# Attention maxima from the high parts of q and k alone, two pieces at a time in the two row halves of TensorE

### What is the reference?

```python
q = query.reshape(B, S, NUM_HEADS, HEAD_DIM).transpose(0, 2, 1, 3)
...
scores = jnp.einsum('bhqd,bhkd->bhqk', q, kj) * SCALE
causal = j0 + k_off > q_idx
scores = jnp.where(causal[None, None], -jnp.inf, scores)
chunk_max = scores.max(axis=-1, keepdims=True)
...
x = _layernorm(x + _L0_attn_ref(x, ...), axis=-1)
x = _layernorm(x + _L0_xattn_ref(x, ctx_2048, ctx_2048), axis=-1)
x = _layernorm(x + _L0_ffn_ref(x, ...), axis=-1)
```

### What does the change do?

Each maxima matmul takes 64 rows: q's high part against k's high part; q's low part is left out of the maxima. Twelve pieces become six pairs. The first of a pair uses rows 0 to 63 and the first bank, the second rows 64 to 127 and the second bank. For that q's high part is loaded into the lower half of `q_shift`, which is also its place for the scores, so the row of maxima moves to row 63 and `q_shift` has four buffers in place of two. TensorE issues a pair in every second third, the order of the pieces is new, and the transpose stands ahead of a scores piece. The buffers for the feed-forward stage's first rows give way, and that stage loads its first tile itself.

```diff
-        q_shift = c.sb("at_q_shift", [P, 2, S], F32R)
+        q_shift = c.sb("at_q_shift", [P, AHEAD, S], F32R)
...
-        order = ((7, 0), (7, 1), (1, 0), (6, 0), (6, 1), (0, 0), (5, 0), (5, 1), (4, 1), (4, 0), (3, 0), (2, 0))
+        order = ((5, 1), (4, 0), (3, 0), (6, 1), (7, 0), (7, 1), (6, 0), (5, 0), (1, 0), (0, 0), (4, 1), (2, 0))
...
+                    sp.dma_start(q_shift[DH:P, a, :].bitcast(F32), q_hi_d[rows, :]).then_inc(q_loaded[a], 16)
...
-                    sp.dma_start(q_shift[0:DH, u, :].bitcast(F32), q_hi_d[rows, :]).then_inc(rest_loaded[u], 16)
-                    sp.dma_start(k_rest[0:DH, u, :].bitcast(F32), k_lo_d[rows, :]).then_inc(rest_loaded[u], 16)
+                    sp.dma_start(k_rest[DH:P, u, :].bitcast(F32), k_lo_d[rows, :]).then_inc(rest_loaded[u], 16)
...
-                        if n == HEADS - 2:
-                            first_rows_ahead()
...
-                def maxima(h, slot):
+                def maxima(h, pair):
...
-                    pe.wait_ge(m_read, n * M_SLOTS + slot + 1)
-                    if slot == 2 * EACH + 2 and not (h is first_head or h is second_head):
+                    pe.wait_ge(m_read, n * M_SLOTS + pair * 2 + 2)
+                    if pair == 4 and not (h is first_head or h is second_head):
                         pe.wait_ge(o_final, n - 1)
-                    out = ps_m[(u * M_SLOTS + slot) % 2]
-                    mm = pe.matmul(out[:, 0:last - first], q_split[:, a, i * P:(i + 1) * P],
-                                   k_twice[:, a, first:last], start=True, stop=True)
-                    mm.then_inc(m_ready, 1)
+                    for half, q in enumerate((q_split, q_shift)):
+                        i, _, first, last = m_pieces[pair * 2 + half]
+                        rows = slice(half * DH, (half + 1) * DH)
+                        pe.matmul(ps_m[half][:, 0:last - first], q[rows, a, i * P:(i + 1) * P],
+                                  k_twice[rows, a, first:last], start=True, stop=True).then_inc(m_ready, 1)
...
                         for x in range(EACH):
-                            if soon:
-                                maxima(soon, (p + 2) % STEPS * EACH + x)
+                            third = ((p + 2) % STEPS) * EACH + x
+                            late_pair = p == 2 and x == 0
+                            if late_pair and after:
+                                transposed_maxima(after)
+                            if soon and third % 2 == 0 and not late_pair:
+                                maxima(soon, third // 2)
                             scores(h, p, x)
-                            if p == 2 and x == 0 and after:
-                                transposed_maxima(after)
+                            if soon and late_pair:
+                                maxima(soon, 0)
                             mask_scores(h, p, x)
...
                     if shared:
-                        dve.wait_ge(m_read, (n + 3) * M_SLOTS + 2 * EACH + 3)
+                        dve.wait_ge(m_read, (n + 3) * M_SLOTS + 2 * EACH + 4)
...
+                    both(after, 3)
+                    if before2:
+                        normalise(before2, after is not None)
+                    if before:
+                        sum_parts(before, 0)
+                    both(after, 4)
+                    both(after, 5)
                     if after:
                         join_maxima(after)
                         shift_row(after)
...
+                    both(after2, 0)
                     if before:
+                        sum_parts(before, 1)
+                    both(after2, 1)
+                    if before:
+                        sum_parts(before, 2)
                         sum_parts(before, 3)
...
+                    both(after2, 2)
...
+                load(first_tile)
                 sp.dma_start(w2[:, :, :].rearrange("p k d -> p (k d)"), w2_t.to_broadcast([P, K * D])
```

More of the change, by code:

```diff
@@ L814, in stage_attention @@
         S_SLOTS = STEPS * EACH
-        CONSTS = 9
+        CONSTS = 8
         def head(i, k):
@@ L859, in load_shift @@
                     sp.wait_ge(m_read, (n + 1) * M_SLOTS + 2)
-                    sp.dma_start(q_shift[DH:DH + 1, u, :].bitcast(F32).rearrange("p (t s) -> p t s", t=TPB),
+                    sp.dma_start(q_shift[DH - 1:DH, a, :].bitcast(F32).rearrange("p (t s) -> p t s", t=TPB),
                                  minus_max[:, u, :].bitcast(F32)).then_inc(shift_loaded[u], 16)
@@ L882, in load_ahead @@
                                      ).then_inc(loaded, 16)
[L884 to L890, removed]
                 def period(h, before2, before, after, after2, after3):
@@ L970, in _ @@
             def _(pe):
-                def maxima(h, slot):
+                def maxima(h, pair):
                     n, a, u, turn4, _ = h
-                    i, _, first, last = m_pieces[slot]
-                    if slot == 0:
-                        pe.wait_ge(q_loaded[a], turn4 * 32 + 32)
+                    if pair == 0:
+                        pe.wait_ge(q_loaded[a], turn4 * 48 + 48)
                         pe.wait_ge(k_loaded[a], turn4 * 32 + 32)
-                    pe.wait_ge(m_read, n * M_SLOTS + slot + 1)
-                    if slot == 2 * EACH + 2 and not (h is first_head or h is second_head):
+                    pe.wait_ge(m_read, n * M_SLOTS + pair * 2 + 2)
+                    if pair == 4 and not (h is first_head or h is second_head):
                         pe.wait_ge(o_final, n - 1)
-                    out = ps_m[(u * M_SLOTS + slot) % 2]
-                    mm = pe.matmul(out[:, 0:last - first], q_split[:, a, i * P:(i + 1) * P],
-                                   k_twice[:, a, first:last], start=True, stop=True)
-                    mm.then_inc(m_ready, 1)
+                    for half, q in enumerate((q_split, q_shift)):
[3 more added lines that the diff above has]
+                                  k_twice[rows, a, first:last], start=True, stop=True).then_inc(m_ready, 1)
                 def transposed_maxima(h):
                     n, a, u, _, _ = h
-                    slot = M_SLOTS - 1
                     pe.wait_ge(m_done, n + 1)
-                    pe.wait_ge(m_read, n * M_SLOTS + slot + 1)
-                    pe.transpose(ps_m[(u * M_SLOTS + slot) % 2][0:TPB, 0:P], mx[:, u, :], ident[:, :]
+                    pe.transpose(ps_m[0][0:TPB, 0:P], mx[:, u, :], ident[:, :]
                                  ).then_inc(t_ready, 1)
@@ L1002, in scores @@
                     if slot == 0:
-                        pe.wait_ge(rest_loaded[u], turn2 * 32 + 32)
+                        pe.wait_ge(rest_loaded[u], turn2 * 16 + 16)
                         pe.wait_ge(shift_loaded[u], turn2 * 16 + 16)
-                    mm = pe.matmul(out, k_rest[:, u, keys], q_shift[:, u, first:last], start=False, stop=part > 0)
+                    mm = pe.matmul(out, k_rest[:, u, keys], q_shift[:, a, first:last], start=False, stop=part > 0)
                     if part > 0:
@@ L1056, in _ @@
                 pe.wait_ge(consts, CONSTS)
-                for slot in range(len(m_pieces)):
-                    maxima(first_head, slot)
+                for pair in range(STEPS * EACH // 2):
+                    maxima(first_head, pair)
                 transposed_maxima(first_head)
-                for slot in range(2 * EACH):
-                    maxima(second_head, slot)
+                for pair in range(EACH):
+                    maxima(second_head, pair)
                 heads(pe, period)
@@ L1075, in maxima @@
                     width = min(last, (i + 1) * P) - first
-                    found = ps_m[(u * M_SLOTS + slot) % 2][:, 0:width]
+                    found = ps_m[slot % 2][:, 0:width]
                     if last > i * P:
@@ L1095, in shift_row @@
                         dve.wait_ge(shift_loaded[u], turn2 * 16)
-                    dve.tensor_scalar(minus_max[:, u, :], ps_m[(u * M_SLOTS + M_SLOTS - 1) % 2][0:TPB, 0:P],
+                    dve.tensor_scalar(minus_max[:, u, :], ps_m[0][0:TPB, 0:P],
                                       -1.0, SHIFT, ALU.mult, ALU.add).then_inc(m_read, 1)
@@ L1113, in normalise @@
                     n, _, u, _, turn2 = h
-                    inverse = ps_m[(3 - u) * M_SLOTS % 2][:, 0:TPB].unsqueeze(2)
+                    inverse = ps_m[0][:, 0:TPB].unsqueeze(2)
                     if shared:
-                        dve.wait_ge(m_read, (n + 3) * M_SLOTS + 2 * EACH + 3)
+                        dve.wait_ge(m_read, (n + 3) * M_SLOTS + 2 * EACH + 4)
                     dve.wait_ge(o_copied, n * OBANKS + 2 * OBANKS)
@@ L1122, in normalise, with both @@
                                       ALU.mult).then_inc(o_final, 1)
+                def both(h, pair):
+                    if h:
+                        maxima(h, pair * 2)
+                        maxima(h, pair * 2 + 1)
                 def period(h, before2, before, after, after2, after3):
```

(27 more changed lines are left out.)

### Where does the old version spend its time?

The page is one execution under the profiler, slowest core; times in us unless marked ns, Lnnn a source line. Parts: engine busy times, 40 slices in busy tenths (PEclk is TensorE's granted clock), DMA queues, the critical chain, the costliest instruction groups (busy, mean ns, idle before and its releaser), DMA issues. The chain is left out here.

```text
span 3296.4 us, 56890 instructions
## 1 busy us (share of the span) xinstructions
PE 3109.4 (94%) x18944; PEld 2580.5 (78%) x18944; DVE 1972.2 (60%) x3804; ACT 1095.4 (33%) x1697; POOL 1373.9 (42%) x685
## 2 busy tenths in 40 slices
PE   6999999994999999999599999999987999999997
PEld 4888888884888888888477777777776888888886
DVE  4555555554333333333477777777764888888887
ACT  3322222223122122122277777777761000000000
POOL 2654555451232232232277777777762222222221
PEclk9999999996999999999799999999998999999998
DMA  6665555554333333332566666666675111112111
GB/s 215 220 217 207 199 201 204 205 186 153 115 121 110 120 121 114 123 118 89 138 170 169 171 168 166 163 169 170 171 222 216 70 65 64 70 59 75 58 70 38
DMA packets 261911, 469.69 MB, mean 142 GB/s; under 512 B 84048, under 2 KB 150224, under 8 KB 261584
## 3 DMA queue, kind: packets, MB, share of 16 engines
q1 hardware_dynamic: 185632, 400.17, 39.5%
q10 hardware_dynamic: 71600, 51.91, 4.7%
q0 software_dynamic: 4608, 16.78, 1.3%
HBM read 308.75 MB, written 159.78 MB: 142 GB/s over the span
## 5 line engine op out<-in xcount | busy, mean ns | idle before, releaser
L952 POOL TENSOR_TENSOR at_w_lo<-at_w_full,at_w_hi 128x1152 f16<-128x1152 f32 x256 | 610.9, 2386 | 283.7 <-ACT at_w_hi L937 282.2
L933 ACT ACTIVATE at_w_full<-at_ps_s 128x512 f32<-128x512 f32 (+3 forms) x768 | 364.8, 486 | 251.3 <-PE at_ps_s L1012 170.8
L1034 PE MATMUL at_ps_o<-at_v_parts,at_w_hi 128*128 128x195 bf16 x2304 | 410.0, 248 | 0.0
L1032 PE MATMUL at_ps_o<-at_v_parts,at_w_lo 128*128 128x130 bf16 x2304 | 391.8, 223 | 1.4 <-POOL at_w_lo L952 1.4
L982 PE MATMUL at_ps_m<-at_k_twice,at_q_split 128*128 128x512 f32 (+2 forms) x768 | 332.6, 435 | 36.0 <-DMA at_k_twice<-k_hi_d 21.9
L1080 DVE CUSTOM_DVE_ANT_0 at_masked<-at_ps_m,at_mask_q 128x384 bf16<-128x384 f32 (+3 forms) x512 | 267.5, 523 | 129.8 <-PE at_ps_m L982 92.5
L71 PE MATMUL pr_ps_q<-pr_xt_hi,pr_w_hi 128*128 128x256 f32 x1024 | 294.3, 287 | 28.4 <-DVE pr_w_lo L718 28.4
L1427 DVE SCALAR_TENSOR_TENSOR ff_vx<-ff_h_x,ff_w 128x1024 bf16<-128x1024 f32 x256 | 315.5, 1232 | 4.5
L937 ACT ACTIVATE at_w_hi<-at_w_full 128x1152 f16<-128x1152 f32 x256 | 298.1, 1164 | 8.1
L72 PE MATMUL pr_ps_q<-pr_xt_lo,pr_w_hi 128*128 128x256 f32 x1024 | 291.7, 285 | 0.0
L73 PE MATMUL pr_ps_q<-pr_xt_hi,pr_w_lo 128*128 128x256 f32 x1024 | 291.6, 285 | 0.0
(11 more groups left out here) (153 smaller groups left out, 7347.2 us busy)
## 6 DMA issues: line engine op xcount, KB each, us to landing
at_k_twice<-k_hi_d SPq DMA_DIRECT2D x128, 256.0 KB, 5.3
v_parts_d<-kv_cv_parts SPq DMA_DIRECT2D x32, 780.0 KB, 6.7
at_v_parts<-v_parts_d SPq DMA_DIRECT2D x64, 390.0 KB, 3.1
kv_xt_raw<-in_x_t SPq DMA_DIRECT2D x32, 512.0 KB, 5.5
kv_w_raw<-in_ctx_t SPq DMA_DIRECT2D x32, 512.0 KB, 6.9
kv_w_raw<-in_ctx_v SPq DMA_DIRECT2D x32, 512.0 KB, 6.8
k_hi_d<-kv_ck_hi SPq DMA_DIRECT2D x32, 512.0 KB, 2.7
k_lo_d<-kv_ck_lo SPq DMA_DIRECT2D x32, 512.0 KB, 3.1
```

Source lines behind the costliest of these rows:

```text
L933: act.activation(w_full[:, p, at + start:at + last], ps_s[slot % 2][:, start - first:last - first], ACT.Exp, scale=DH ** -0.5).then_inc(w_ ...
L952: pool.tensor_tensor(w_lo[:, p, :], w_full[:, p, :], w_hi[:, p, :], ALU.subtract).then_inc(w_lo_ready, 1)
L1032: pe.matmul(o_tile(i, VLESS), w_lo[:, p, at:at + P], v_parts[:, u, j, 0:VLESS], start=opens, stop=False, skip_group_check=True)
L1034: mm = pe.matmul(o_tile(i, VCOLS), w_hi[:, p, at:at + P], v_parts[:, u, j, :], start=False, stop=j == min(i, TPB // 2), skip_group_check=True)
```

### What were the times without the change?

| what | value |
|---|---|
| time before, median of 3 runs | 3299.6 us (3295.56 to 3301.42) |
| the profiled execution's own time | 3298.08 us |
| its span in the profile | 3296.4 us |
| TensorE (PE) busy over the span | 3109.4 us, 94% |
| VectorE (DVE) busy | 1972.2 us, 60% |
| ScalarE (ACT) / GpSimd (POOL) busy | 1095.4 / 1373.9 us, 33% / 42% |
| maxima matmuls, L982 | x768, 332.6 us busy, mean 435 ns |
| first and last start of a maxima matmul | 1607.2 and 2457.4 us |

### Faster or slower?

The kernel now needs 2.4% more time.

The changed kernel takes 3380.2 us (median of 4 runs, 3378.0 to 3390.4), against 3300.5 us before on the same chip: a ratio of 1.0243, 95% interval 1.0218 to 1.0268. It is slower by about 80 us.

The account below looks back on a forecast made before the run. The prediction took TensorE to bound attention, its saving spent on waiting for VectorE. It summed 3299.6 + 16 (attention, 0.25 us longer per head) + 5 (feed-forward first rows), rounded down to 3318 us, range 3260 to 3350.

Parts of the forecast that it names:

- TensorE sets the pace: In the attention stage TensorE was taken to set the pace, busy for 98.6 of 100 us.
- Two halves at once save 1.2 us per head, 77 us: Maxima pairs in attention: only the longer piece counts, 2304 columns fewer, at most 1.4 us per head, taken as 1.2.
- New waits for VectorE cost 1.45 us per head: In attention, both maxima banks fill together, so TensorE stalls at three places and smaller ones, 1.45 us per head.
- The third wait, behind the two sums: The last wide pair of a head stands behind two sums in VectorE's order, about 0.4 us.
- The feed-forward stage's first rows cost about 5 us: At the feed-forward stage's start the first rows are no longer found loaded, costing about 5 us.
- The direction: The whole kernel was forecast to become slower, chance 0.54, against 0.34 for faster and 0.12 for the same.

### Why was the prediction wrong?

The forecast was slower, 3318 us, in a range of 3260 to 3350 us. The kernel became slower by more, 3380 us. The main cause is one that the prediction didn't have: going from 128-row to 64-row matmuls and back costs TensorE about 0.28 us each time, and the traces show the weight loads no longer hidden under the matmuls in front of them. With six pairs per head and 64 heads that is 107 us: the pairs in one row half took 3431.9 us, the same pairs over 128 rows 3324.5 us on the same chip. Running the two halves side by side gives 55 us of it back: in one half the kernel is 134 us slower than before, in two halves 80 us.

In sequence, each kernel against the kernel before on its own chip: pairs and the rest of the change +27 us, change of rows +107 us, side by side -55 us, in all about +80 us. The terms are net ones, for a step that makes TensorE slower also shortens its waits for VectorE.

- **TensorE sets the pace: right.** It was busy for 98.6 of 100 us before, and a change that touches TensorE's time alone, halving the rows of the maxima matmuls in the old order, moved the kernel by 234 us (one run).
- **Two halves at once save 1.2 us per head, 77 us: this step failed.** That they run at once was right: the two matmuls start within 0.01 us of each other, and against both pieces in one half a head gets 0.87 us shorter (15.32 to 14.45 us), worth 55 us net. TensorE's waits for VectorE grew there from 0.31 to 0.58 us per head, so the saving alone is some 1.1 us per head, an estimate from these figures and near the forecast. What failed is that nothing was taken off for entering and leaving the 64-row form. A pair of 512-wide pieces, from the last value matmul to the second scores matmul, takes 0.83 us in two halves and 0.70 us as two 128-row matmuls. In place of TensorE's gain of 77 us stands a loss of about 53 us: the row halves make the kernel 80 us slower than before, the same pairs over 128 rows 27 us.
- **New waits for VectorE cost 1.45 us per head: much too large.** With 128-row pairs, all waits kept, a head took 13.66 us instead of 13.36. The waits for the normalisation and the shift row are there, 8.3 and 3.8 us in 21 heads of the changed kernel, 0.58 us per head; before, TensorE waited 0.16 us per head for the reductions, so 0.42 us is new. The third wait, behind the two sums, wasn't among the waits seen. Putting the normalisation one pair later only moved its wait (3377.9 us).
- **The feed-forward stage's first rows cost about 5 us: near.** In the changed kernel's trace GpSimd waits 6.80 us for their transfer, a wait that the trace before doesn't have. The stretch from the last normalisation to the first transpose grew by 8.5 us. This is from one pair of executions, and the stretch varies otherwise too: in the kernel before with 64-row maxima, which loads these rows ahead, it took 15.0 us instead of 9.7.
- **The direction was right for another reason than the one given.** The waits were too large and the saving on TensorE had the wrong sign, and the two errors partly cancelled. That the kernel became slower, as forecast, was luck.

The Trainium skill, "TensorE: Matmul & The Clock Gate", Part 3 (Packing small matmuls), says that matmuls in different row groups run concurrently, their starts some 4 ns apart. The trace agrees as far as it resolves: 2108.52 us for both. The same part of the Trainium skill, under "The mechanism", says that a weight load is pulled ahead of matmuls in flight when its row group doesn't conflict with theirs, or when it goes to the background weight buffer, and its list says more strictly that it overlaps them only when the row group differs. A 64-row load behind a 128-row matmul has a row group in common with it, and the trace agrees that it isn't hidden: it begins 0.17 us after that matmul's start. A 128-row load behind a 128-row matmul has so too, yet it begins 0.01 us after the matmul's start: here the traces differ from the strict form, and the measurement decides.

The 27 us that the 128-row pairs are slower than before are a median. Their profiled execution was 33.5 us longer than that of the kernel before: 14.5 us in the attention stage, 9.7 us at the start of the feed-forward stage and 9.1 us ahead of attention. In the attention stage the heads' pace of 0.30 us more makes 19 us, and a shorter end of the stage gives some back. TensorE's waits for VectorE grew there from 0.16 to 0.55 us per head, more than the head did; what each of the two waits is worth was not separated. Also open is the time ahead of attention: VectorE's first attention instruction came 7.1 us later in the changed kernel's trace, in stages whose code is the same; in the other traces it came at 1593.3 us with the code of before and at 1596.8 to 1604.4 us with the code of the change.

### What carries over to other kernels?

Before packing small matmuls into row halves, price each excursion from 128-row to 64-row matmuls and back (0.28 to 0.30 us here) against the columns saved, and read it from starts, not from idle time, since most of it hides in busy time. By these prices packing should pay where many 64-row matmuls follow each other; no run here tried that. Where full matmuls stand on both sides, padding to 128 rows is cheaper, here by 0.13 us for a pair of 512-wide pieces. Putting off the work that an in-order engine waits for need not shorten the time: the wait moved here came back one pair later, nearly as long (8.1 us in 300 us, 8.3 before the move).

### What did the runs show of the hardware?

- The weight load of a 64-row matmul waits for the 128-row matmul ahead (0.17 to 0.18 us from start to start, 0.01 us between two 128-row ones), and so does a 128-row load behind a 64-row matmul (0.43 us behind the start of a 512-wide one).
- A VectorE multiplication of 128x512 float32 took 688 ns with one input in PSUM, and 2312 ns in the mean with both in SBUF beside GpSimd's subtraction with two SBUF inputs. With both in SBUF and GpSimd idle it took 0.69 us. The Trainium skill, "SBUF — State Buffer", section "SBUF: two separate sides", says that VectorE with two SBUF inputs and a GpSimd operation that reads SBUF share a port pair as an exclusive lock, so that the second one waits for the first to end. The trace agrees: GpSimd's subtraction ran from 2103.01 to 2105.40 us, and VectorE's multiplication, begun at 2103.55, ended at 2105.94.
